# Splits, norms and scalings moved from VectorE to GpSimd and ScalarE in an attention kernel, biases folded, weights split in four parts

### What does this kernel compute?

```python
# first block, per image
h_ = group_norm(x)                                # 32 groups, * gn_scale + gn_bias
q, k, v = conv1x1(h_, wq, bq), conv1x1(h_, wk, bk), conv1x1(h_, wv, bv)
attn = softmax(einsum('bhcn,bhcm->bhnm', q, k) * c ** -0.5)      # 1024 x 1024, 4 heads
x = x + conv1x1(einsum('bhnm,bhcm->bhcn', attn, v), wo, bo)
# second block, per image
g_x = maxpool2(conv1x1(x, g_w, g_b))              # 128 channels, 256 positions
f = einsum('bnc,bck->bnk', x, maxpool2(x))        # 1024 x 256
y = softmax(f) @ g_x
out = batch_norm(conv1x1(y, W_w, W_b)) + x        # with given mean and variance
```

### What does the change do?

- In the loop, `normlo`, `onorm`, `osplitlo`, `xlo` and the low part of `phi` go from VectorE to GpSimd, between its sums; in the prologue and the tail these stay on VectorE.
- The norm of the second image is made by ScalarE alone, twice from x (plain and rounded), with a scale and an offset; ScalarE also scales the first image's probabilities.
- The biases of v and of g are no longer added to the data: a small product `fold` carries them into the output bias and into the batch norm's offset.
- Pooling is one reduction over both axes in place of two maxima.
- The weights are split in four parts (q, k, v, out and g). ScalarE rounds each, VectorE subtracts for q and k, GpSimd for v and the rest, which GpSimd starts after the residuals of the first image's input. The loads are ordered: first image, weights of q and k, second image, other weights.
- Warming matmuls come in three batches (10, 2, 9) in place of one of 8; the statistics of the second image go behind the first projections; the order of the tasks in the loop and the tail is a new one. The first pair's `q` of (1, 0) goes from the loop to the stretch ahead of it.

```diff
-                    nc.vector.scalar_tensor_tensor(ol[:, j, cols(n)], o[:, p, cols(n)], vec[:, V_BV + j:V_BV + j + 1],
-                                                   oh[:, j, cols(n)].bitcast(F32), ALU.add,
-                                                   ALU.subtract).then_inc(o_split, 1)
...
+                elif kind == "osplitlo":
+                    p, n = arg // NH, arg % NH
+                    pool.wait_ge(o_hi[arg], 1)
+                    nc.gpsimd.tensor_tensor(ol[:, p % 2, cols(n)], o[:, p, cols(n)],
+                                            oh[:, p % 2, cols(n)].bitcast(F32), ALU.subtract).then_inc(o_split[arg], 1)
+                elif kind == "xlo":
+                    b, n = arg
+                    pool.wait_ge(x1_hi, CC * x_parts_count(b, n))
+                    nc.gpsimd.tensor_tensor(x_lo(b, slice(0, CC), n), xs[:, CC * b:CC * b + CC, cols(n)],
+                                            x_hi[b][:, 0:CC, cols(n)].bitcast(F32), ALU.subtract).then_inc(
+                                                x1_split[arg], 1)
...
+            for g in range(steps_of(UNITS)):
+                for place in range(PLACES):
+                    if place == 2:
+                        sums(g)
+                    for t in at(PLACES * g + place):
+                        if t["on"] == "pool":
+                            take(t)
...
+            pool.wait_ge(h_split[0, NH - 1], CC)
+            weights_lo("v")
+            weights_lo("og")
...
+                elif kind == "wlo":
+
+                    dve.wait_ge(w_hi[arg], 1)
+                    nc.vector.tensor_tensor(wl[:, :, W_PART[arg]], wraw[:, :, W_PART[arg]],
+                                            wh[:, :, W_PART[arg]].bitcast(F32), ALU.subtract).then_inc(w_split[arg], 1)
...
-                        last = nc.vector.tensor_tensor(pool1[:, mo, :].rearrange("p (r c) -> p r c", r=SIDE // NH),
-                                                       rows[:, :, :, 0], rows[:, :, :, 1], ALU.max)
...
+                        last = nc.vector.tensor_reduce(phi[:, mo, :], pooled(xs[:, CC * b + mo, cols(n)]), axis=AX.XY,
+                                                       op=ALU.max)
...
 PROLOGUE = [
-    ('stats', 0), ('stats', 1), ('bnvar', 0), ('gmean', 0), ('stats', 2), ('dev', 0), ('gvar', 0), ('gain', 0),
-    ('norm', (0, 0)), ('whi', 0), ('norm', (0, 1)), ('normlo', (0, 0)), ('whi', 1), ('warm', 0), ('q', (0, 0)),
-    ('stats', 3), ('normlo', (0, 1)), ('k', (0, 0)), ('lo', ('q', (0, 0))), ('k', (0, 1)), ('max', (0, 4, 0)),
...
+    ('bnvar', 0), ('warm', (0, 10)), ('stats', 0), ('stats', 1), ('gmean', 0), ('dev', 0), ('wlo', 'k'), ('whi', 'q'),
+    ('gvar', 0), ('warm', (1, 2)), ('whi', 'k'), ('gain', 0), ('norm', (0, 0)), ('norm', (0, 1)), ('normlo', (0, 0)),
+    ('warm', (2, 9)), ('wlo', 'q'), ('k', (0, 0)), ('normlo', (0, 1)), ('q', (0, 0)), ('stats', 2), ('k', (0, 1)),
+    ('stats', 3), ('gmean', 1), ('dev', 1), ('max', (0, 2, 0)), ('lo', ('k', (0, 0))), ('lo', ('q', (0, 0))),
...
-            for i in range(B * CC):
-                sp.dma_start(xs[:, i, :], x[i]).then_inc(x_loaded[i], 16)
-            for k, part in enumerate(W_PART):
-                sp.dma_start(wraw[:, :, part], w_all[:, :, part]).then_inc(w_loaded[k], 16)
+            for b in range(B):
+                for i in range(CC * b, CC * b + CC):
+                    sp.dma_start(xs[:, i, :], x[i]).then_inc(x_loaded[i], 16)
+                sp.dma_start(wraw[:, :, W_LOAD[b]], w_all[:, :, W_LOAD[b]]).then_inc(w_loaded[b], 16)
```

More of the change, by code:

```diff
@@ L152 @@
+    ('max', (0, 1, 1)), ('max', (0, 6, 0)), ('v', (0, 0)), ('max', (0, 3, 1)), ('table', 0), ('max', (0, 0, 1)),
+    ('max', (0, 6, 1)), ('max', (0, 4, 0)), ('max', (0, 4, 1)), ('max', (0, 7, 1)), ('v', (0, 2)), ('shift', 0),
+    ('v', (0, 3)),
 ]
 FILL = [
-    ('lo', ('k', (0, 0))), ('q', (0, 1)), ('lo', ('k', (0, 1))), ('gmean', 1), ('dev', 1), ('gvar', 1),
-    ('lo', ('q', (0, 1))), ('bn', 0), ('gain', 1),
+    ('lo', ('k', (0, 1))), ('lo', ('q', (0, 1))), ('gain', 1), ('fold', 0), ('q', (1, 0)), ('lo', ('q', (1, 0))),
@@ L195, in plan @@
     for t in tasks:
+        t["on"] = "pool" if isinstance(t["when"], int) else "dve"
         t["by"] = freed_by.get(t["kind"])
         if t["by"]:
-            banks = range(8) if t["when"] in ("pro", "tail") else RING
+            banks = {"pro": (0, 1, 2, 3) + RING, "tail": range(8)}.get(t["when"], RING)
             t["bank"] = min(banks, key=lambda k: freed_at(last[k]) if k in last else -1)
@@ L218, in order @@
         return [(t["kind"], t["arg"]) for t in tasks if t["kind"] in kinds]
-    projections, splits, residuals = order("q", "k"), order("osplitlo"), order("out")
+    projections, residuals = order("q", "k"), order("out")
     gains = order("bnvar", "gain")
@@ L255, in program @@
         bn_b = sb("bn_b", [P, CC])
+        offset = sb("offset", [P, B * CC])
+        folded = sb("folded", [P, 2 * CC])
         mx = sb("mx", [P, 2, 2 * QT, NH])
@@ L284, in program, with phi_hi_lo @@
         x_hi = (qhh, k2)
+        def phi_hi_lo(b, n):
+            return [phi_part(b, i).rearrange("p (m k) -> p m k", m=CC)[:, :, cols(n, KH)] for i in range(2)]
         def x_lo(b, cc, n):
@@ L303, in program @@
         var_ready, std_ready, gain_ready = sem("var_ready"), sem("std_ready"), sem("gain_ready")
-        w_hi, w_split = sem("w_hi"), sem("w_split")
+        w_hi, w_split = [{part: sem(f"{name}_{part}") for part in ("q", "k", "v", "og")} for name in ("w_hi", "w_split")]
         normed, h_hi, h_split = [{(b, n): sem(f"{name}{b}{n}") for b in range(B) for n in range(NH)}
@@ L313, in program @@
         max_ready, recip_done = sem("max_ready"), sem("recip_done")
-        o_normed, o_hi, o_split = sem("o_normed"), sem("o_hi"), sem("o_split")
-        x1_ready, x1_hi, x1_split = sem("x1_ready"), sem("x1_hi"), sem("x1_split")
-        phi_split, g_ready = sem("phi_split"), sem("g_ready")
-        fmax_ready, probs_ready = sem("fmax_ready"), sem("probs_ready")
+        o_normed, o_hi, o_split = [[sem(f"{name}{u}") for u in range(UNITS)] for name in ("o_normed", "o_hi", "o_split")]
+        x1_ready, x1_hi = sem("x1_ready"), sem("x1_hi")
+        x1_split, phi_made, phi_hi, phi_split = [
+            {(b, n): sem(f"{name}{b}{n}") for b in range(B) for n in range(NH)}
+            for name in ("x1_split", "phi_made", "phi_hi", "phi_split")]
+        g_ready, folded_ready = sem("g_ready"), sem("folded_ready")
+        fmax_ready, frec_ready = sem("fmax_ready"), sem("frec_ready")
+        probs_ready = [sem(f"probs_ready{b}") for b in range(B)]
         bn_ready, x_offset = sem("bn_ready"), sem("x_offset")
-        W_PART = (slice(0, 2 * C), slice(2 * C, WCOLS))
+        W_LOAD = (slice(0, 2 * C), slice(2 * C, WCOLS))
+        W_PART = {"q": slice(WQ, WQ + C), "k": slice(WK, WK + C), "v": slice(WV, WV + C), "og": slice(WO, WCOLS)}
         def half(h):
@@ L444, in spare_halves, with weights_lo @@
                 pool.sem_inc(consts_ready, 1)
[L446 to L449 removed]
+            def weights_lo(part):
+                pool.wait_ge(w_hi[part], 1)
+                c = W_PART[part]
                 nc.gpsimd.tensor_tensor(wl[:, :, c], wraw[:, :, c], wh[:, :, c].bitcast(F32),
[L451 removed]
+                                        ALU.subtract).then_inc(w_split[part], 1)
@@ L453, in _, with sums @@
             spare_halves(0)
-            weights_lo(0)
-            weights_lo(1)
-            pool.wait_ge(w_split, 2)
+            pool.wait_ge(h_split[0, NH - 1], CC)
+            weights_lo("v")
+            weights_lo("og")
+            pool.wait_ge(w_split["og"], 1)
             spare_halves(1)
-            for u in range(UNITS):
-                if u >= 2:
+            def sums(g):
+                u, t = g // TILES, g % TILES
+                if t == 0 or g == steps_of(UNITS) - 1:
+                    return
+                if t == 1 and u >= 2:
@@ L461, in _ @@
                     wait_made(pool, of["den", u - 2])
                 e = esum[:, u % 2, :]
-                for t in range(1, TILES - (u == UNITS - 1)):
-                    g = TILES * u + t
-                    pool.wait_ge(exp_done, g + 1)
-                    if t > 1:
-                        pool.wait_ge(summed, sums_of(g - 1))
-                    a = ex[:, (g - 1) % EXP_BUFS, :] if t == 1 else e
-                    nc.gpsimd.tensor_tensor(e, a, ex[:, g % EXP_BUFS, :], ALU.add).then_inc(summed, 1)
+                pool.wait_ge(exp_done, g + 1)
@@ new lines, in sums, with take @@
+                if t > 1:
+                    pool.wait_ge(summed, sums_of(g - 1))
+                a = ex[:, (g - 1) % EXP_BUFS, :] if t == 1 else e
+                nc.gpsimd.tensor_tensor(e, a, ex[:, g % EXP_BUFS, :], ALU.add).then_inc(summed, 1)
+            def take(t):
+                kind, arg = t["kind"], t["arg"]
+                if kind == "normlo":
+                    b, n = arg
+                    pool.wait_ge(normed[arg], CC)
```

(141 more changed lines are left out.)

172 lines of the change are left out of this document (81 added, 91 removed), and 13 rows, old and new, of tables (LOOP, TAIL).

### What does the profiler show before the change?

The page is one execution under the profiler, slowest core; times in us unless marked ns, Lnnn a source line. Parts: engine busy times, 40 slices in busy tenths (PEclk is TensorE's granted clock), DMA queues, the critical chain, the costliest instruction groups (busy, mean ns, idle before and its releaser), DMA issues.

```text
span 283.8 us, 3499 instructions
## 1 busy us (share of the span) xinstructions
PE 258.4 (91%) x1136; PEld 156.9 (55%) x1136; DVE 219.0 (77%) x360; ACT 140.7 (50%) x208; POOL 151.9 (54%) x79
## 2 busy tenths in 40 slices
PE   0659969999999999999999999999789999989995
PEld 0647746554454757457665555565345766446851
DVE  3797986978997769856888867987997366895844
ACT  0555255544564755343565556237324685633570
POOL 8296004486669567658636876656676566700000
PEclk9999979999999999999999999999999999999999
DMA  7504010211000131000004010000000000000123
GB/s 267 215 0 109 6 38 18 56 37 40 0 1 3 37 74 40 2 0 1 2 13 98 0 40 0 0 1 3 0 0 2 2 0 0 2 0 0 74 77 148
DMA packets 4625, 9.97 MB, mean 35 GB/s; under 512 B 832, under 2 KB 1024, under 8 KB 4608
## 3 DMA queue, kind: packets, MB, share of 16 engines
q1 hardware_dynamic: 4464, 9.73, 11.6%
q10 hardware_dynamic: 144, 0.01, 0.0%
HBM read 3.42 MB, written 2.10 MB: 19 GB/s over the span
## 4 chain that ended last, share of the span: by engine, by line
PE 68%; DVE 21%; ACT 3%; POOL 3%; issue 2%; DMA 1%; POOLq 1%; ACTq 0%; DVEq 0%
PE ps L959 17%; PE ps L943 9%; PE ps L865 9%; PE ps L944 8%; DVE mx L700 7%; PE ps L813 6%; PE ps L814 6%; PE ps L815 5%; PE ps L876 2%; DVE khl L693 2%; PE ps L920 2%; PE ps L926 2%; POOL esum L469 2%; DMA vec<-vecs 1%; DVE khl L743 1%
## 5 line engine op out<-in xcount | busy, mean ns | idle before, releaser
L469 POOL TENSOR_TENSOR esum<-esum,ex 128x1024 f32<-128x1024 f32 x47 | 113.9, 2423 | 46.5 <-ACT ex L583 44.3
L700 DVE TENSOR_REDUCE mx<-ps 128x1 f32<-128x512 f32 x128 | 82.3, 682 | 26.8 <-PE ps L865 25.8
L583 ACT ACTIVATE ex<-ps 128x1024 f32<-128x1024 f32 x64 | 65.3, 1023 | 64.5 <-PE ps L944 63.9
L959 PE MATMUL ps<-ex,vt 128*64 128x512 f32 x256 | 61.9, 604 | 0.0
L943 PE MATMUL ps<-qhh,khl 128*128 128x512 f32 x128 | 53.3, 416 | 0.0
L944 PE MATMUL ps<-q,k 128*128 128x512 f32 x128 | 50.8, 397 | 0.0
L865 PE MATMUL ps<-khl,qhh 128*128 128x512 f32 (+1 forms) x128 | 46.5, 425 | 3.5 <-DVE mx L700 2.8
L469 POOL TENSOR_TENSOR esum<-ex 128x1024 f32<-128x1024 f32 x8 | 19.2, 2405 | 40.6 <-ACT ex L583 40.6
L865 PEld LDWEIGHTS ps<-khl,qhh 128*128 128x128 f32 (+1 forms) x128 | 22.9, 189 | 24.5 <-DVE mx L700 12.7
L943 PEld LDWEIGHTS ps<-qhh,khl 128*128 128x128 f32 x128 | 24.4, 191 | 17.1 <-issue 10.9
L959 PEld LDWEIGHTS ps<-ex,vt 128*64 128x64 f32 x256 | 15.7, 136 | 29.9 <-issue 24.8
(11 more groups left out here) (125 smaller groups left out, 345.5 us busy)
## 6 DMA issues: line engine op xcount, KB each, us to landing
xs<-x SPq DMA_DIRECT2D x4, 512.0 KB, 5.2
qhh<-qhh SPq DMA_DIRECT2D x16, 128.0 KB, 2.3
k<-khl SPq DMA_DIRECT2D x8, 256.0 KB, 3.4
out<-xs SPq DMA_DIRECT2D x8, 256.0 KB, 2.0
wraw<-w_all SPq DMA_DIRECT2D x1, 640.0 KB, 8.9
wraw<-w_all SPq DMA_DIRECT2D x1, 512.0 KB, 8.0
q<-stage SPq DMA_DIRECT2D x16, 2.0 KB
ww<-ww_all SPq DMA_DIRECT2D x1, 128.0 KB, 8.5
```

The costliest lines, as they stand in the source:

```text
L469: nc.gpsimd.tensor_tensor(e, a, ex[:, g % EXP_BUFS, :], ALU.add).then_inc(summed, 1)
L583: nc.scalar.activation(ex[:, g % EXP_BUFS, :], flat[:, cols(g % 2, 2 * HALF)], ACT.Exp, scale=SCALE).then_inc(exp_done, 1)
L700: nc.vector.tensor_reduce(mx[:, u % 2, j, n:n + 1], w, axis=AX.X, op=ALU.max).then_inc(freed["dve"], 1)
L959: last = nc.tensor.matmul(ps[half(h), ACC, :], vt[:, p // 2, t, c:c + HC], ex[:, g % EXP_BUFS, cols(h)], start=(t == 0), stop=(t == TILES ...
```

### What were the times without the change?

| what | value |
|---|---|
| median of 3 runs | 285.03 us (284.84 to 285.89) |
| the profiled execution | 285.5 us, its span 283.8 us |
| TensorE matmul busy | 258.4 us (91%) |
| VectorE busy | 219.0 us (77%) |
| ScalarE busy | 140.7 us (50%) |
| GpSimd busy | 151.9 us (54%) |
| chain that ended last | TensorE 68%, VectorE 21%, ScalarE 3%, GpSimd 3% |

### What was predicted before the run?

The prediction took TensorE to bound the loop and most gain to come from the ends: prologue 4.5, loop 2 and tail 1 us, together 7.5, so 285.0 becomes 277.5 us, range 271.5 to 283.

### Faster or slower?

Run time went down by 3.6%.

The changed kernel took 275.02 us (median of 4 runs, 274.39 to 276.61) against 285.46 us before in the same job: a ratio of 0.9642, 95% interval 0.9601 to 0.9683, 10.4 us less. The span of the profiled execution fell from 283.8 to 273.5 us.

The account below looks back on a forecast made before the run.

Parts of the forecast that it names:

- TensorE bounds the loop, a lighter VectorE gives back only gaps: Loop: TensorE is the limit, busy 27.55 of 30 us from 200 to 230; its 2.45 us idle should mostly go, 2 us.
- Weights late in the prologue: Prologue: the first projection, at 17.18 us, waits for GpSimd's subtraction; following the first residuals at 14.91 wins 2.3 us.
- Warming spares the slow start, 2 us: Prologue: earlier warming matmuls spare ten slow matmuls, 0.63 us each where later ones took 0.39; about 2 us, an estimate.
- the second image's statistics: Start of the loop: the second image's mean and variance leave it, about 1 us, a guess.
- The prologue's sum, 4.5 us: Prologue: all gains there together, after about 1 us taken back by VectorE's weight residuals and the moved statistics; about 4.5 us.
- The tail, 1 us: Tail: the shorter pooling and the folded bias give about 1 us, a guess.
- GpSimd falling behind, 289 us: Units 5 and 6: GpSimd falls behind and TensorE waits, ending at about 289 us; chance of slower 0.10.

### Why the prediction came close, and which terms were off

The forecast was 277.5 us with a gain of 7.5 us; it took 275.02 us and gained 10.4. The direction and the places were right; two terms were off: the loop's gain was three times the 2 us forecast, and the 2 us for warming did not come in the profiled execution. That the sum fits as well as it does is in part luck.

**The main cause.** Two parts of the change make most of the gain, each measured by undoing it alone. With the prologue put back the kernel took 279.43 us, so the new prologue is worth 4.4 us. With residuals and normalisation put back on VectorE, six of them some places later, it took 279.08 us, so moving them is worth 4.1 us. Most of that second part is stretching, operations on VectorE that take longer beside GpSimd's: with all but 8 of GpSimd's 55 sums left out, so that little runs beside them, the same put-back at the same places cost 1.0 us (276.41 against 275.37), and the operations fell from 1.10 to 0.68 us and from 0.83 to 0.69. In the put-back with all sums one residual, begun during a sum, took 2.19 us, and TensorE then waited 1.47 us. The two parts leave about 2 us of the gain, in which the one-step pooling, the folded biases and the new order were not told apart.

**TensorE bounds the loop, a lighter VectorE gives back only gaps: right, and mis-sized.** The forecast put 2 us on the loop. TensorE's idle time from 50 to 250 us fell from 4.59 to 1.51 us, but the loop gave about 6: with the old prologue, from the end of the first unit (70.42, before 70.39) to that of the last (245.07, before 251.08). The forecast took the one stretch with the largest gap, 2.45 us between 200 and 230, and left out the smaller gaps. Between the same two copies, before and with the old prologue, TensorE's idle time fell by 3.2 us (4.64 to 1.44) and its busy time by 2.7 (175.99 to 173.26). Four matmuls fewer stand there (780, before 784), since more of the scores were made ahead of the first copy: about 1.6 us at 0.4 us each. Where the last us of busy time went is not shown; the ends of matmuls are modelled.

**Weights late in the prologue: right.** The first projection went from 17.18 to 14.04 us, 3.1 us for the 2.3 foreseen. The stretched pair of residuals went from 4.73 to 1.41 us, for the same reason as in the loop: GpSimd no longer subtracts beside it.

**Warming spares the slow start, 2 us: missed in the profiled execution.** Eight of the first projections' matmuls still took 0.60 to 0.63 us, after 42 warming instructions in place of 16; before, ten took 0.63 to 0.80. The warming had raised the clock: from 7.5 to 14.2 us the granted clock was full. But TensorE was idle from 11.75 to 14.04, waiting for VectorE's residuals, and from 14.3 to 17.6 us the granted clock was at half of full. So the step left out TensorE's wait between the warming and the projections. The wait does not come out the same in every execution: with the residuals put back on VectorE, which leaves the prologue as it is, the warming itself still ran at the half level (9.6 to 12.9 us), the first projections' matmuls took 0.39 to 0.48 us, and the clock was at half from 26.7 to 30.0 instead. What the clock gave in the profiled execution came later. Before, TensorE waited 2.73 us for the second image's statistics ahead of the first scores, and then the granted clock was at half:

```profile
38.98 0.56 PE L836 MATMUL ps<-spread,group 128*128 128x2 f32 x2 [2.73 <-DVE spread L643]
...
39.00:42.30 3.30, 3.30 (x9) 2.68 (x10) 2.40 (x9) 2.38 (x4) 0.00 (x0) 0.50 0.29 63
```

In the stretches 30 to 40 and 40 to 50 us it was 0.95 and 0.88 of full before, and 1.00 in both after, since these statistics no longer hold TensorE up there; the forecast had put 1 us on them, as a guess.

**The prologue's sum, 4.5 us: right by its size (4.4), but not as an earlier start.** The first exponential came at 41.60 us, before at 41.61. The first scores were ready at 39.8 now, but ScalarE was rounding the queries of a projection that the list now puts ahead of the loop until 40.29, and then loaded its table for 1.28 us. What was won is work that TensorE has behind it by then: 41.35 us busy in the first 50, 34.01 before, of which warming takes 7.3 and 3.8, so 3.8 us more of other work. Among it are that projection, which was in the loop before, and some 1.5 us of the folded biases, which are new work for TensorE. The sum fits although its warming term did not come as meant, which is luck.

**The tail, 1 us: about right.** From the last accumulator copy to the end it took 32.0 us, before 32.7. Whether the shorter pooling or the folded bias gave these 0.7 us is not shown.

**GpSimd falling behind, 289 us: did not come.** It was busy for 28.45 of the 30 us from 200 to 230, and TensorE for 29.30 of them. With 47 sums left out the kernel took 275.37 us, so its load cost nothing. The danger was real in another way: with the order of the tasks as before, the changed kernel took 289.0 us, and TensorE waited 3.8 us in one piece for a residual on GpSimd. With that order and the residuals on VectorE it took 290.2 us, so it is the order and the other moved work, not GpSimd alone, that decides. Part of these 289 and 290 us can come from the places that our edit chose for the new tasks; how much stays open.

### What carries over to other kernels?

Look in the trace for one operation with two durations: a mean of 1.10 us for what takes 0.69 alone says that VectorE and GpSimd hold each other up, and the excess counts on the critical path where VectorE's next result frees a bank that TensorE waits for. Choose what to move by that, and not by busy time: 26.3 us more on GpSimd cost nothing here, while the same VectorE work cost 1.0 us unstretched and 4.1 us stretched. An order of tasks made for one kernel need not fit a changed one: with the order of before the changed kernel took 289.0 us, slower than the 285.5 us before the change. The move of the residuals is not shown as the reason, for with them on VectorE it took 290.2 us.

### What did the runs show of the hardware?

Not only two SBUF operands count. Beside GpSimd's sums a subtraction of a scalar from one fp32 SBUF operand, 128x512, took 1.19 us in the mean; as a norm in the prologue, where GpSimd was idle, such an operation (with two scalars) took 0.54. A subtraction of two operands took 1.49 us and 0.69 alone; a reduction with one operand kept 0.67. The Trainium skill, SBUF — State Buffer, section Who interferes with whom, has it that operations such as copies and scalar arithmetic can enter modes of VectorE that use a second pair of ports, shared with GpSimd, that two SBUF inputs contend with GpSimd's reads, and that a reduction never does on this chip; the three means agree.

The stretching is a wait for the end of the other's instruction. With the residuals and normalisation put back on VectorE, nine of the loop's operations with two SBUF operands took over 0.76 us; all nine were begun during a sum of GpSimd, and each ended 0.54 or 0.55 us after the end of that sum, which is less than the 0.69 us of such an operation alone. With the one-operand subtractions added, sixteen of these took over 0.76 us, and each ended 0.28 or 0.29 us after the end of GpSimd's operation beside it. By the Trainium skill, SBUF — State Buffer, section Summary: rules for kernel authors, where VectorE has two SBUF inputs or is in a 2-port mode and GpSimd reads SBUF, the second to start blocks until the first has finished; these rows agree, within the roughness of GpSimd's recorded ends. Operations with one such operand from PSUM and one from SBUF were not stretched: the low parts of q and k took 0.74 and 0.75 us in the mean with all sums, and the same without 47 of them. The loss goes both ways: with the two-operand subtractions added, GpSimd's own product `o<-o,rden` rose from 1.28 to 1.60 us.
